# All shared chunks of the first feed-forward layer ahead of its routed tiles

**Profiler page.** The page is one execution under the profiler, slowest core; times in us unless marked ns, Lnnn a source line. Parts: engine busy times, 40 slices in busy tenths (PEclk is TensorE's granted clock), DMA queues, the critical chain, the costliest instruction groups (busy, mean ns, idle before and its releaser), DMA issues.

```text
span 1336.4 us, 23677 instructions
## 1 busy us (share of the span) xinstructions
PE 1135.1 (85%) x7836; PEld 856.9 (64%) x7836; DVE 737.3 (55%) x1637; ACT 670.3 (50%) x1472; POOL 456.0 (34%) x532
## 2 busy tenths in 40 slices
PE   3881599999976999999999998899786999999850
PEld 2770488888863565565564554466675888888750
DVE  4866543334344778778778856245475333434453
ACT  6853255555533655655656645354362555555420
POOL 4581433334050322323313010022184333331576
PEclk9996699999987999999999999899797999999985
DMA  8641698889330111111111100445272566674344
GB/s 296 159 127 64 148 248 199 215 209 197 98 103 21 48 44 36 48 34 46 48 32 48 17 16 17 126 95 127 63 284 68 137 147 156 152 154 101 99 146 149
DMA packets 202851, 151.00 MB, mean 113 GB/s; under 512 B 156145, under 2 KB 184434, under 8 KB 201970
## 3 DMA queue, kind: packets, MB, share of 16 engines
q1 hardware_dynamic: 188818, 111.83, 31.9%
q0 software_dynamic: 13632, 37.24, 10.9%
q10 hardware_dynamic: 288, 0.42, 0.1%
HBM read 65.57 MB, written 46.66 MB: 84 GB/s over the span
## 4 chain that ended last, share of the span: by engine, by line
PE 65%; DVE 12%; DMA 7%; POOL 6%; ACT 5%; issue 4%; SPq 0%; POOLq 0%; DVEq 0%; ACTq 0%
PE ps L691 15%; PE ps L766 6%; PE ps L767 6%; PE ps L768 6%; PE ps L785 6%; PE ps L786 6%; PE ps L787 6%; PE ps L945 4%; PE ps L971 4%; DMA dyn<-dyn 4%; PE ps L912 4%; POOL dyn L605 3%; DVE dyn L1330 1%; DVE ov_lo L1330 1%; PE ps L979 1%
## 5 line engine op out<-in xcount | busy, mean ns | idle before, releaser
L1330 DVE SCALAR_TENSOR_TENSOR dyn<-dyn 128x512 f16<-128x512 f32 (+1 forms) x228 | 166.7, 736 | 313.5 <-ACT dyn L1050 313.4
L1090 ACT ACTIVATE dyn<-ps,cst 128x256 f32<-128x256 f32 x440 | 182.5, 465 | 287.8 <-PE ps L768 262.7
L766 PE MATMUL ps<-dyn,ov_hi 128*128 128x256 f16 x880 | 245.9, 279 | 21.9 <-DMA dyn<-dyn 21.9
L785 PE MATMUL ps<-ov_hi,dyn 128*128 (+1 forms) x880 | 243.0, 276 | 20.7 <-DVE dyn L1330 20.7
L593 POOL DMA_INDIRECT dyn<-xd,token x156 | 154.9, 993 | 277.6 <-DMA dyn<-dyn 192.8
L767 PE MATMUL ps<-dyn,ov_hi 128*128 128x256 f16 x880 | 246.1, 280 | 0.0
L768 PE MATMUL ps<-dyn,ov_lo 128*128 128x256 f16 x880 | 245.9, 279 | 0.0
L786 PE MATMUL ps<-ov_hi,dyn 128*128 (+1 forms) x880 | 242.9, 276 | 0.0
L787 PE MATMUL ps<-ov_lo,dyn 128*128 (+1 forms) x880 | 242.8, 276 | 0.0
L605 POOL DMA_INDIRECT dyn<-yg,gidx x128 | 128.8, 1006 | 116.2 <-DMA yg<-dyn 76.1
L1050 ACT ACTIVATE dyn<-dyn 128x512 f16<-128x512 f32 (+1 forms) x236 | 155.4, 659 | 17.6 <-DVE dyn L1631 2.7
(11 more groups left out here) (218 smaller groups left out, 1784.9 us busy)
## 6 DMA issues: line engine op xcount, KB each, us to landing
yg<-dyn SPq DMA_DIRECT2D x78, 256.0 KB
b<-w_experts SPq DMA_DIRECT2D x10, 512.0 KB, 4.3
spill_hi<-ov_hi SPq DMA_DIRECT2D x9, 512.0 KB, 3.3
spill_lo<-ov_lo SPq DMA_DIRECT2D x9, 512.0 KB, 4.6
x<-x_in SPq DMA_DIRECT2D x8, 512.0 KB, 10.6
dyn<-w_experts SPq DMA_DIRECT2D x8, 512.0 KB, 4.1
xd<-dyn SPq DMA_DIRECT2D x8, 512.0 KB, 3.5
qd<-b SPq DMA_DIRECT2D x8, 512.0 KB, 2.6
```

What stands on the lines that cost most here:

```text
L766: pe.matmul(dst, we_hi[:, w], moving(0, c), start=c == 0, stop=False)
L785: pe.matmul(dst, hh(u)[:, k, tok], we_hi[:, w], start=k == 0, stop=False)
L1090: act.activation(gel[:, k, :], P[(u % 2) * 2 + g][:, (k % 2) * TR:(k % 2 + 1) * TR], ACT.Gelu, scale=1.0 / (SX * SW), bias=cst[:, bass.ds( ...
L1330: return dve.scalar_tensor_tensor(dst, src, scale, hi, ALU.mult, ALU.subtract)
```

**Timings so far.**

| | us |
|---|---|
| median of 3 runs (lowest to highest) | 1334.81 (1332.43 to 1338.06) |
| profiled execution, its own time | 1338.24 |
| its span | 1336.4 |
| PE (TensorE) busy | 1135.1 (85%) |
| DVE (VectorE) busy | 737.3 (55%) |
| ACT (ScalarE) busy | 670.3 (50%) |
| POOL (GpSimd) busy | 456.0 (34%) |
| PE busy from 110 to 150 us of the span | 4.69 of 40, granted clock 0.50 |
| PE busy from 400 to 430 us of the span | 18.48 of 30, granted clock 0.67, 0.84, 0.64 |
| one GELU of a quarter tile on ACT (mean) | 0.465 |
| one copy on ACT at L1050 (mean) | 0.659 |

**Computes.**

```python
x = x + 0.5 * ffn(layernorm(x))
x = x + attn(layernorm(x))        # a scan over 8 chunks of 64 tokens per sequence
x = x + 0.5 * ffn(layernorm(x))

def ffn(flat):
    probs = softmax(flat @ router_w + router_b)
    topk_probs, topk_idx = top_k(probs, 2)
    weights = zeros_like(probs).at[arange(T)[:, None], topk_idx].add(topk_probs)
    shared_out = gelu(flat @ sw1 + sb1) @ sw2 + sb2
    h1 = gelu(einsum('td,edh->teh', flat, rw1) + rb1)
    expert_out = einsum('teh,ehd->ted', h1, rw2) + rb2
    return shared_out + einsum('ted,te->td', expert_out, weights)
```

**Patch.** All sixteen shared tiles of the first layer stand ahead of the routed tiles. `BEFORE[0]` counts the shared chunks ahead of the routed tiles; it also sets the order in the programs of TensorE and ScalarE. On ScalarE the splits of weights stay behind the tiles that they stood behind, except the last (expert 7, `split_weights(8)`), which comes after the sixteenth tile instead of the twelfth. On VectorE the table work (`choice_weights`, `place_experts`, `row_one_hots`, `half_one_hots(0, 0)`) is spread behind tiles 12 to 14, in another order, and the splits 6 to 8 come behind tile 15. Behind the routed tiles nothing of the shared expert is left: the last tile is drained, and `take_back`, `attn_stats` and `attn_xn` of chunk 0 follow.

```diff
-BEFORE = (6, 4)
+BEFORE = (NM, 4)
...
@@ ScalarE, first layer
                 hidden(u)
                 if u + 2 < NM:
                     front_high(0, u + 2)
-                else:
+                elif u < 12:
                     split_weights(u - 4)
...
@@ VectorE, first layer
                 elif u == 10:
                     place_rows(0, 1)
                     split_weights(4)
-                else:
+                elif u == 11:
                     split_weights(5)
-            row_one_hots(0)
-            choice_weights(0)
-            place_experts(0)
-            half_one_hots(0, 0)
+                elif u == 12:
+                    choice_weights(0)
+                    place_experts(0)
+                elif u == 13:
+                    row_one_hots(0)
+                elif u == 14:
+                    half_one_hots(0, 0)
             split_weights(6)
             half_one_hots(0, 1)
             split_weights(7)
...
-            for M in range(BEFORE[0], NM):
-                for h in range(2):
-                    next_tile(shared_at(0, M, h))
-                if M == BEFORE[0]:
-                    take_back(0, 0)
-                    attn_stats(0)
-                    attn_xn(0)
             drain()
+            take_back(0, 0)
+            attn_stats(0)
+            attn_xn(0)
             attn_low(0)
```

**Estimate beforehand.** The prediction took VectorE's program up to the row table as the bound. Its terms, 19 at the front, -8 at the routed end and +2 for the clock, gave +13, so 1347.8 us; it predicted 1347 us, range 1338 to 1356.

**After the run.** New time over old: 1.0038, so close to no change.

| | before | after |
|---|---|---|
| median of 15 runs, us (lowest to highest) | 1332.50 (1328.19 to 1338.06) | 1336.33 (1334.62 to 1343.81) |
| ratio to before, 95% interval | | 1.0038 (1.0021 to 1.0055) |
| the profiled execution's own time / its span, us | 1338.24 / 1336.4 | 1334.78 / 1332.9 |

The kernel became slower by 0.38%, about 5.1 us (2.8 to 7.3). The two profiled executions stand the other way round, because the one of before lies at the upper end of its runs and the one of after at the lower end of its own. So their spans cannot be subtracted; stages can, where the same work has the same ends.

What follows compares the result with a forecast made beforehand.

Steps and rivals of the forecast that it cites:

- the chain through VectorE: Split 5 to the row table: VectorE works without a break, the first routed gather waits; routed tiles start about 19 us later.
- the 4 us for tiles that wait for each other: Four moved tiles at the front wait for each other across TensorE (clock 0.50), ScalarE and VectorE: estimated +4 us.
- the start of the sum: Time of the kernel before, from which the forecast counted: 1334.8 us.
- The wait for tile 12: Front: VectorE waits from 121.8 to 128.5, as ScalarE reaches tile 12's GELU only after split 7: +6.7 us.
- VectorE's own work for four tiles: Front: each moved tile costs VectorE two low parts and an eviction, 3 x 0.69; four cost +8.3 us.
- The end of the routed stage: Last routed output to transposed attention chunk, 35.6 us: the wait behind the last shared tiles goes, -8 us.
- TensorE's clock at the first projections: TensorE idles through the chain after the routed tiles, so its clock should be lower for the first projections: +2 us.
- The way out that was named: Early routed stage: transposes' waits (8.3 and 9.9 us) vanish, front costs only 15: about 1324 us; chance of faster 0.07.

Runs made afterwards that it cites:

- front alone: Plain-copy kernel before with sixteen shared tiles ahead of the routed tiles, and the four tiles of chunks 6 and 7 computed again behind: 1340.33 us, 12.2 over its base.
- end alone: Plain-copy kernel before with twelve shared tiles ahead and none behind the routed ones (shared expert of chunks 6 and 7 left out): 1318.25 us, 9.9 under its base.

**Why the prediction was wrong.**

The prediction was slower by about 12 us, 1347 us with a range from 1338 to 1356. The kernel became slower by 5.1 us (1336.33 us). The direction held, and so did the chain through VectorE that was named for it; the sizes of several terms did not, above all the 4 us for tiles that wait for each other, which measured 0.7 us. Another 2.3 us of the missed time come from the start of the sum: it was 1334.8 us, the median of three runs, and over fifteen runs the kernel before takes 1332.5 us.

**Main cause.** The table of rows that the routed tiles wait for is made by VectorE, which works through its program in order. Four shared tiles were put into that program ahead of the table. From the split of weights that stands behind the twelfth shared tile (split 5) to the table it took 23.97 us before and 38.61 after, +14.6 us. In runs with plain copies in place of the transposing DMAs, in the base too, the kernel with this front alone was 12.2 us slower than its base, and the routed stage behind it gave nothing back (212.35 us against 212.04). The move also freed the end of the routed stage, by 9.3 us in all (2.6 from the last tile, 6.7 from there to the first projection); with the end alone the kernel was 9.9 us faster than its base. The balance is +5.3 us in the stages, and 5.1 us in the measured times.

The Trainium skill's page "PSUM — Partial Sum Buffer", section "Engine vs sequencer instructions", states that VectorE's and ScalarE's queues are strictly first in, first out; this trace agrees, since VectorE waited 6.57 us for tile 12 while table work that needed nothing of that tile stood behind it.

**The wait for tile 12.** Forecast: 6.7 us, because ScalarE reaches the GELU of tile 12 only after the split of expert 6's weights, which waits for their load. Measured: 6.57 us; ScalarE's GELU starts at 124.03 us, as that split ends. When 4.5 us of table work were moved into this wait, the table came 2.3 us earlier and the kernel took 0.44% less than its base: the wait was a real part of the chain, but new waits at the next tile, 1.7 us in all, took most of the rest of the gain back.

**VectorE's own work for four tiles.** Forecast: 8.3 us, two low parts and an eviction each at 0.69 us. Measured, without the waits: 7.3 us, 1 us less, because one operation starts about 0.60 us behind the other though each takes 0.69 (tile 14 holds VectorE for 1.80 us, from 138.94 to 140.74).

**Waits of the tiles for each other: the step that failed at the front.** Forecast: +4 us, with TensorE at half clock; no row stood behind this figure. Measured: 0.7 us, inside tile 12; VectorE never waited for tiles 13 to 15. The table work between the low parts covered each tile's round, and TensorE did not stay at its lower level: the granted clock was 0.50, the lower of its two levels (1.2 GHz), from 110 to 120 us, then 0.84 and 0.98 as the tiles came back to back. An estimate for such rounds must subtract the work that the waiting engine has to do in between. Where 4.5 us of that work were moved ahead of tile 12, waits of 0.70 and 0.83 us did appear at tile 13. How much the higher clock saved beside this, no run shows. This term was 3.3 us too large; the front came to 14.6 instead of 19.

**The end of the routed stage: a term left out.** Forecast: 8 us saved from the last routed output to the transposed first attention chunk. Measured: 6.7 us to the projection, mostly because the transpose took 4.79 us instead of 3.67. But the forecast started at the last output and took that as given. The tiles are pipelined, with the second product of a tile behind the first product of the next; with no next tile, the last routed tile was evicted 2.62 us behind the one before it instead of 5.24. Together 9.3 us instead of 8.

**TensorE's clock at the first projections: a loss that did not come.** Forecast: +2 us, since TensorE now idles through the chain; no row stood behind the size. Measured, from the first projection to the first one of the scan: 39.45 us, against 40.17 before. This is no gain either: with plain copies the stage took 39.15 us before the change, and 39.26 and 39.85 us in two executions of the same changed kernel. The granted clock was indeed lower where the projections start (0.50, the lower level, from 400 to 410 us, against 0.67 before), and higher from 420 to 430 us (0.81 against 0.64). The first 24 products took 7.97 us instead of 7.33, but 6.72 and 8.22 us in those two executions of one kernel, so one profile of each cannot say what the idling cost.

In sum: the forecast of +13 less 4.4 at the front, 1.3 at the end and the 2 of the clock is +5.3, against 5.1 measured.

**The way out that was named.** The forecast gave as its strongest opposite that the later start would remove the waits for transposes early in the routed stage, worth 18 us. The profile of after has one such row in its chain (9.10 us) where the profile of before has two (8.31 and 9.94). But such a row is as long as the transfer, from its issue to its landing, and not as long as the wait. TensorE's waits for transposes in the routed stage (total, count, longest), before and then after:

```profile
PE ps L766 <- DMA dyn<-dyn: 13.6, 3, 10.7
```

```profile
PE ps L766 <- DMA dyn<-dyn: 12.4, 2, 10.7
```

The 10.7 us is the wait for the first routed tile, in both. The two others cost TensorE 2.9 us of idling before, and the one 1.7 us after. Behind the longer of the two the next output came 9.06 us after the one before it instead of about 5.24. The 18 us of the two rows were not there to gain. With plain copies in place of the transposes, a row of 7.6 to 7.9 us stood in the chain in four of the six profiles, with the early and with the late start alike, and TensorE idled 0.2 to 0.5 us for it. That it hangs on the change is not shown.

**What to carry to other kernels.**

Idle time of one engine is not free room: before work is moved into it, follow the engine that ends the stage, here VectorE, and count what the moved work costs there, the waits that it brings into the program's order included. The Trainium skill's page "Perfetto Trace Analysis", section "Optimization Strategy", states that interleaving regimes whose most-contended engines differ may improve performance, and that one should look for the gaps of the engine for which one optimises; here TensorE's gap was filled with 20.5 us more work and the table still came 14.6 us later, because the limit of that stage was VectorE. A transfer's row in a chain of waits is not its price either: look up how long the engine behind it stood idle. When work is taken away behind a pipelined stage, count from the last tile's start and not from its output: the drain itself gets shorter, here by 2.6 us.

**What the runs showed that I had not expected.**

Plain copies in place of all the transposing DMAs made the kernel before only 0.43% faster (0.9957, 0.9940 to 0.9974): they are nearly all off the path. The copy ahead of the first routed tile landed in 2.32 us where the transpose took 3.92 us, yet the copy of the first attention chunk took 2.85 to 4.13 us, not much less than the transpose there (3.67 and 4.79 us).

A transfer of 7.6 to 7.9 us stood in the chain early in the routed stage with plain copies too; it was issued behind two loads of attention weights and one of constants. The transpose itself is then not needed for it. It cost little: of two executions of the same changed kernel the one with this row in its chain took 216.05 us from the table to the last routed output but one, and the one without it 215.69.
